# Row normalisations of a four-layer graph network, batched by two windows, with deeper rings for the rows that wait

## The chip, the cores and the metric

The kernel runs on one core of a Trainium2 chip. The metric is device time in microseconds (us) of one execution, the median of several runs.

## The reference

50,000 node rows of 128 floats pass through four residual blocks; 25,000 edges, sorted by destination, connect them. Each block starts with a row normalisation and a ReLU:

```python
def _layernorm(x, axis=-1, eps=1e-05):
    m = jnp.mean(x, axis=axis, keepdims=True)
    v = jnp.var(x, axis=axis, keepdims=True)
    return (x - m) / jnp.sqrt(v + eps)
...
    h = jnp.maximum(_layernorm(x, axis=-1), 0.0)
    x = x + _L0_gnn_ref(h, edge_index, L0_gnn_W, L0_gnn_b)
    h = jnp.maximum(_layernorm(x, axis=-1), 0.0)
    x = x + _L1_gnn_ref(h, edge_attr_128, src, dst, L1_gnn_Wq, ...)
    h = jnp.maximum(_layernorm(x, axis=-1), 0.0)
    x = x + _L2_gnn_ref(h, edge_index, edge_type_4, edge_weight, ...)
    h = jnp.maximum(_layernorm(x, axis=-1), 0.0)
    x = x + _L3_gnn_ref(h, edge_index, L3_gnn_W1, ...)
    return x
```

L0 is three graph convolutions, L1 three hops of edge attention (scores, a softmax over each destination's edges, values), L2 two relational convolutions, L3 five layers with batch normalisation. The change touches only the four row normalisations.

## The kernel before

**Tiling.** The unit is a window: a tile of 128 partitions by 512 numbers, which is 4 slots of 128 rows. There are 49 windows of rows that are the destination of an edge slot (`EW = 49`, "own" or edge windows) and 49 windows of the other rows ("plain" windows, the last with 84 partitions). The program is a sequence of stages (`nc.Block`), each with five hand-written instruction streams: PE, DVE, ACT, POOL and SP, which meet through counting semaphores. A stream is executed in the order in which the code writes it. A stage ends with a barrier.

**A normalisation** has five steps, all helpers. `ln_measure` (DVE): one `bn_stats` per 128 numbers of a row, so 4 per window and 8 for a pair (an edge window and a plain window), then 6 small operations on 4 or 8 columns, which end in the variance (`ve`). `ln_root` (ACT): one square root on those columns (`sq`). `ln_factors` (DVE): a reciprocal and one more small operation, in `arrange` two (`nb`). `ln_apply` (ACT): 4 activations per window that scale, shift and clip the rows (`no`). A DMA then stores them. Batch `q` uses buffer `q % 2` of each small array.

**Where it is used.** The loop variable `w` runs over the 49 windows and each stream handles older windows further down its iteration.

- `arrange`, the first long stage: POOL gathers an edge window (4 indirect DMAs), SP loads a plain window, DVE builds one-hot masks for PE (`count`, then `vacant`, then `choose`/`picked`, each a loop of 49) and after every third window calls `ln_step(q)`: measure batch `q`, then make the factors of batch `q - 1`. A batch is one pair. ACT normalises it and SP stores it. SP's stream is: five loads; then for `q = 0..48`: `store(q)` (waits for `no`), `load(q + 5)`; then a broadcast of a long line (`SHI`, 4.8 MB), which the second `choose`/`picked` loop needs; then the remaining loads. In that second loop batches of two edge windows are normalised and POOL scatters them to DRAM, 4 indirect DMAs per window. The plain tiles (and later these windows) live in a ring of 7 (`RZ`), the gathered ones in a ring of 5 (`RE`).
- `gcn_pass`, layer 2: in iteration `w` DVE scans window `w`, adds the residual of `w-2`, makes the factors of `w-3` and measures `w-2`. ACT evacuates window `w`, applies `w-3`, roots `w-2`.
- `attention_values`, hop 2: in iteration `w` DVE multiplies window `w`, scans `w-1` (a product with a carry along the window), adds the residual of `w-2`, measures `w-2`, makes the factors of `w-3`. PE transposes what was scanned. ACT's iteration `w` waits for the transposed window `w` (`tr`), which comes after the scan in DVE's iteration `w+1`. It then evacuates it (`last_values`, which the residual needs), roots `w-1`, applies `w-2`, stores `w-3`.
- `relation_pass`, layer 1: DVE multiplies four times per window (`typed`), adds residuals, scans, makes the factors of `w-4` and measures `w-3` last.

Of the kernel before, what the change touches and what calls it, by code (L numbers as in the profile page):

```python
# [11 lines left out]
P = 128  # L12
N = 50000
E = 25000
J = 4
# [398 lines left out]
def ln_measure(nc, v, m, s, q, tiles):  # L414
# [13 lines left out]
    mean2, diff, sq = (st[:, 48 + 8 * c:48 + 8 * c + k].unsqueeze(2) for c in range(3))  # L428
# [17 lines left out]
def ln_factors(nc, v, m, s, q, k, dis=None):  # L446
# [3 lines left out]
    after(v, s["no"], q - 1)  # L450
# [5 lines left out]
    nc.vector.scalar_tensor_tensor(out=nb.unsqueeze(2), in0=m.lnst[q % 2][:, 48:48 + k].unsqueeze(2), scalar=-0.5,  # L456
# [12 lines left out]
def ln_buffers(m):  # L469


    m.lnst = [m.wide[:, 0:72], m.wide[:, 72:144]]
    m.lnve = [m.wide[:, 144:152], m.wide[:, 152:160]]
    m.lnrs = [m.wide[:, 160:168], m.wide[:, 168:176]]
    m.lnnb = [m.wide[:, 176:184], m.wide[:, 184:192]]
# [11 lines left out]
def arrange(nc, m):  # L487

    RE, RZ, RH = 5, 7, 7
    GROUP, GROUPS = 98, 4  # L490
    pair = lambda k: tile(m, k, 2).rearrange("p (j f) -> p j f", j=J)
    xe, zb = [pair(25 + 2 * k) for k in range(RE)], [pair(35 + 2 * k) for k in range(RZ)]
# [17 lines left out]
    m.iota2, m.iotac, m.iotap = m.bias_row[:].bitcast(BF16), m.wide[:, 192:388].bitcast(BF16), m.wide[:, 388:392]  # L510
# [4 lines left out]
    with semaphores(nc, "arr", names) as s, nc.Block() as block:  # L515
        ge, se = ([s[f"{n}{k}"] for k in range(RE)] for n in ("ge", "se"))
        lz, fz, sc = ([s[f"{n}{k}"] for k in range(RZ)] for n in ("lz", "fz", "sc"))
        BATCHES = EW + (EW + 1) // 2

        def batch(q):  # L520

            if q < EW:
                return [(xe[q % RE], P), (zb[q % RZ], parts(EW + q))]
            return [(zb[(PW + v) % RZ], P) for v in range(2 * (q - EW), min(2 * (q - EW) + 2, EW))]

        @block.sync
        def _(sp):
# [10 lines left out]
            def store(q):  # L538
                p = parts(EW + q)
                sp.wait_ge(s["no"], q + 1)  # L540
# [15 lines left out]
            for z in range(EW + 5, PW + EW):  # L556
                load(z)
# [5 lines left out]
        def _(pool):  # L563
# [17 lines left out]
            for v in range(EW):  # L581
                z = PW + v
                pool.wait_ge(s["no"], EW + v // 2 + 1)
# [70 lines left out]
        def _(v):  # L654
# [22 lines left out]
            def ln_step(q):  # L677
                for x in range(q, q + 1 if q < BATCHES else q):
                    tiles = batch(x)
                    if x < EW:  # L680
                        v.wait_ge(ge[x % RE], 16 * J * (x // RE + 1))
                        v.wait_ge(lz[x % RZ], 16 * (x // RZ + 1))
                    else:
                        for i in range(len(tiles)):
                            z = PW + 2 * (x - EW) + i
                            v.wait_ge(lz[z % RZ], 16 * (z // RZ + 1))
                    ln_measure(nc, v, m, s, x, [(y[:, :, 0:P], p) for y, p in tiles])
                if q >= 1:
                    ln_factors(nc, v, m, s, q - 1, J * len(batch(q - 1)),
                               m.dis_n[:, (q - 1) * 2 * J:q * 2 * J] if q - 1 < EW else None)  # L690
# [68 lines left out]
            for w in range(EW):  # L759
                vacant(w)  # L760
                if w % 3 == 2:
# [7 lines left out]
            for w in range(EW):  # L769
# [3 lines left out]
                if w % 3 == 2:  # L773
                    ln_step(q)
                    q += 1
            while q < EW:
# [68 lines left out]
def gcn_pass(nc, m, layer, table, dest):  # L845
# [5 lines left out]
    R, RX, RO = 3, 5, 4  # L851
# [4 lines left out]
    xe, xp = [t(k) for k in range(27, 32)], [t(k) for k in range(32, 37)]  # L856
# [4 lines left out]
    names = ("w ld0 ld1 ld2 lp0 lp1 lp2 g0 g1 g2 to tp tg sc na hs hp py pp t1 ho hq st0 st1 st2 st3 sq0 sq1 sq2 sq3 "  # L861
             "lx0 lx1 lx2 lx3 lx4 lz0 lz1 lz2 lz3 lz4 sx0 sx1 sx2 sx3 sx4 xe xp bs ba ve sq rc nb no")
    with semaphores(nc, "gcn", names) as s, nc.Block() as block:
# [83 lines left out]
        def _(v):  # L947
# [23 lines left out]
            def measure(w):  # L971
# [3 lines left out]
                ln_measure(nc, v, m, s, w, [(jview(xe[x]), P), (jview(xp[x]), parts(EW + w))])  # L975

            for w in range(EW + 3):
# [13 lines left out]
                if final and w >= 3:  # L991
                    ln_factors(nc, v, m, s, w - 3, 2 * J)
# [1010 lines left out]
```

## Time and profile before

| | us |
|---|---|
| median of 3 runs | 6682.37 (6681.62 to 6684.08) |
| the profiled execution, its own time | 6678.3 |
| its span | 6676.6 |

| engine | busy us | share of the span |
|---|---|---|
| PE (matmul) | 4561.3 | 68% |
| DVE | 4942.5 | 74% |
| POOL | 3254.6 | 49% |
| ACT | 3028.1 | 45% |

No engine is busy throughout, since each stage has a limit of its own, so the page's totals do not tell what a change to one stage is worth. What decides is the steady state of the stage: which instruction waits last in a window's cycle. The stages in which row normalisations run are `arrange` (about 60 to 843 us of the span), `gcn_pass` layer 2 (about 1391 to 1810), `attention_values` hop 2 (about 2910 to 3130) and `relation_pass` layer 1 (about 3610 to 4080).

### The profile page before, as it was taken

What the parts mean: (1) busy time and instruction counts of PE and PEld (TensorE: products, weight loads), DVE (VectorE), ACT (ScalarE), POOL (GpSimd) and SP (SyncE); (2) the same over time, 40 slices, a digit from 0 to 9 for tenths busy, and PEclk for the clock granted to TensorE, in tenths of its full rate; (3) what the DMA queues carried; (4) which work ended last, traced back from release to release, by engine and by line L of the source; (5) the groups of instructions that cost most, each with busy time, mean ns of one, the idle gap of its engine ahead of it and who ended that gap; (6) DMA issues with size and microseconds to landing.
All of it is one profiled execution on the core that took longest, in us unless ns stands there. A gap on an engine that the chain in (4) does not pass through costs nothing. (4 is left out here: it accounts for less than half of the span.)

```text
span 6676.6 us, 80314 instructions
## 1 busy us (share of the span) xinstructions
PE 4561.3 (68%) x21659; PEld 2796.4 (42%) x21659; DVE 4942.5 (74%) x11084; ACT 3028.1 (45%) x6119; POOL 3254.6 (49%) x3345
## 2 busy tenths in 40 slices
PE   3554567866597887955998996686776877768000
PEld 1123356755443433422776664344444444434000
DVE  8997767779867667687556997877877878777443
ACT  2333334434443434445333553376766867667000
POOL 3334766754372552711554444607246072460777
PEclk7555689988898999977999998999999999999555
DMA  4544388879753544545445776676676766658444
GB/s 158 172 153 147 110 248 272 263 252 290 247 155 99 151 115 135 156 120 175 151 152 174 246 248 196 191 248 206 209 228 188 253 207 211 223 185 240 153 153 145
DMA packets 1092815, 1272.49 MB, mean 191 GB/s; under 512 B 138248, under 2 KB 696325, under 8 KB 1092052
## 3 DMA queue, kind: packets, MB, share of 16 engines
q1 hardware_dynamic: 825262, 841.06, 38.8%
q0 software_dynamic: 119168, 259.73, 14.9%
q10 hardware_dynamic: 147946, 166.58, 7.0%
q8 instruction: 187, 3.06, 0.2%
q14 instruction: 252, 2.06, 0.1%
HBM read 751.05 MB, written 525.91 MB: 191 GB/s over the span
## 5 line engine op out<-in xcount | busy, mean ns | idle before, releaser
L828 POOL DMA_INDIRECT pool<-HA,src x1568 | 1516.7, 967 | 1685.1 <-POOLq L55 1085.3
L88 PE MATMUL ps<-ident,pool 128*128 128x128 f32 (+1 forms) x5684 | 893.7, 286 | 622.3 <-DVE pool L1786 238.3
L88 PEld LDWEIGHTS ps<-ident,pool 128*128 128x128 f32 (+1 forms) x5684 | 684.6, 146 | 1160.8 <-issue 862.7
L835 DVE TENSOR_TENSOR_SCAN ps<-keep,ps 128x512 f32<-128x512 bf16 x392 | 506.3, 1292 | 531.1 <-ACT ps L1736 271.1
L464 ACT ACTIVATE pool<-pool,wide 128x128 f32<-128x128 f32 x1568 | 627.1, 480 | 243.2 <-DVE wide L456 228.9
L828 POOL DMA_INDIRECT pool<-HB,src x392 | 406.2, 1036 | 471.0 <-PE ps L1473 176.9
L828 POOL DMA_INDIRECT pool<-HC,src_c x392 | 379.4, 968 | 418.6 <-POOLq L55 299.8
L1908 PE MATMUL ps<-pool,w_sb 128*128 128x512 f32 x980 | 518.8, 613 | 64.0 <-DMA w_sb<-in_L_gnn_W_dram 47.4
L1953 POOL DMA_INDIRECT pool<-XZ,perm x392 | 384.9, 982 | 295.3 <-PEq L1941 176.2
L1524 DVE TENSOR_TENSOR pool<-pool,ps 128x512 f32<-128x512 f32 x392 | 266.6, 681 | 257.0 <-PE ps L1436 256.4
L1444 PE MATMUL ps<-pool 128*128 128x512 f32 x784 | 403.3, 597 | 31.4 <-DVE pool L835 31.4
L1892 ACT ACTIVATE pool<-pool,shift,scale 128x512 f32<-128x512 f32 x490 | 394.3, 805 | 47.2 <-DMA pool<-Z 37.6
L1925 DVE BATCH_NORM_STATS2 stats<-pool 128x6 f32<-128x512 f32 x490 | 339.3, 692 | 74.7 <-ACT pool L1898 66.4
L1915 PEld LDWEIGHTS ps<-ident,pool 128*128 128x128 f32 x1960 | 244.6, 141 | 253.7 <-issue 139.2
L423 DVE BATCH_NORM_STATS2 wide<-pool 128x6 f32<-128x128 f32 x1568 | 324.4, 278 | 35.2 <-issue 33.5
L1736 ACT ACTIVATE ps<-ps,shift,scale 128x512 f32<-128x512 f32 x392 | 287.4, 757 | 112.7 <-PE ps L88 90.1
L1931 DVE COPY pool<-ps 128x512 f32<-128x512 f32 x490 | 329.4, 674 | 0.0
L841 DVE SCALAR_TENSOR_TENSOR ps<-keep,ps 128x512 f32<-128x512 bf16 x147 | 102.4, 696 | 305.3 <-PE ps L1097 305.3
L573 POOL DMA_INDIRECT pool<-in_x_dram,perm x196 | 188.3, 961 | 275.0 <-DMA XH<-pool 228.5
L1703 PE MATMUL ps<-pool,w_sb 128*128 128x512 f32 (+1 forms) x490 | 294.0, 686 | 25.0 <-ACT pool L1751 24.7
L1898 ACT ACTIVATE pool<-ps 128x512 f32<-128x512 f32 x490 | 290.5, 593 | 11.1 <-PE ps L1908 8.5
L1915 PE MATMUL ps<-ident,pool 128*128 128x128 f32 x1960 | 293.1, 273 | 0.0
(316 smaller groups left out, 10622.6 us busy)
## 6 DMA issues: line engine op xcount, KB each, us to landing
pool<-HA SPq DMA_DIRECT2D x728, 256.0 KB, 2.6
HA<-pool SPq DMA_DIRECT2D x388, 256.0 KB, 2.6
HA<-pool ACTq DMA_DIRECT2D x340, 256.0 KB, 2.8
Z<-pool SPq DMA_DIRECT2D x240, 256.0 KB
pool<-Z SPq DMA_DIRECT2D x240, 256.0 KB
XH<-pool SPq DMA_DIRECT2D x97, 512.0 KB, 3.8
pool<-XH SPq DMA_DIRECT2D x194, 256.0 KB, 4.9
HB<-pool ACTq DMA_DIRECT2D x194, 256.0 KB, 3.1
```

Of the source, the lines that this page charges most:

```text
L88: t = nc.tensor.transpose(out[:, j * p:(j + 1) * p], tile[:p, j * P:(j + 1) * P], ident[:p, :p])
L423: ins = nc.vector.bn_stats(st[:p, c:c + 6], x[:p, j, :])
L464: r = nc.scalar.activation(y[:p, j, :], x[:p, j, :], ACT.Relu, bias=m.lnnb[q % 2][:p, c:c + 1], scale=m.lnrs[q % 2][:p, c:c + 1])
L828: pool.indirect_dma_start(out=out[:, j, :], out_offset=None, in_=table, in_offset=bass.IndirectOffsetOnAxis(ap=cols[:, w * J + j:w * J + j ...
L835: return nc.vector.tensor_tensor_scan(out, m.keep[:, w * WIN:(w + 1) * WIN], x, 0.0 if before is None else before[:, WIN - 1:WIN], ALU.mul ...
L1444: nc.tensor.matmul(bM[w % 2][:], w4[r], mr[r], start=(r == 0), stop=(r == J - 1), skip_group_check=True).then_inc(s["mm"], 1)
L1892: nc.scalar.activation(act_t[i % 3][:, 0:c], x[:, 0:c], ACT.Relu, bias=m.shift[:], scale=m.scale[:]).then_inc(s["a"], 1)
L1908: nc.tensor.matmul(bS[i % 4][:, 0:c], m.w_sb[:], act_t[i % 3][:, 0:c], start=True, stop=True).then_inc(s["pz"], 1)
L1915: x = nc.tensor.transpose(bY[k % 4][:p, j * P:(j + 1) * P], yT[k % 4][:, j * p:(j + 1) * p], m.ident[:])
L1925: nc.vector.bn_stats(m.stats[:, w * 6:w * 6 + 6], yT[i % 4][:, 0:c]).then_inc(s["bs"], 1)
L1931: nc.vector.tensor_copy(ho[k % RO][:p], bY[k % 4][:p]).then_inc(s["hv"], 1)
L1953: pool.indirect_dma_start(out=xz[u][:p, j, :], out_offset=None, in_=m.XZ, in_offset=bass.IndirectOffsetOnAxis(ap=m.perm[:p, w * J + j:w * ...
```

## The change

The small operations are done once for two windows. `bn_stats` of the first window of a batch is issued in its own iteration without the small operations, those of both windows follow the second. `lnst` and its companions get twice the columns (`ln_buffers`), and two constants of `arrange` that lay behind them move to other tiles. What holds rows until they can be normalised gets more buffers: pairs in `gcn_pass` from 5 to 8, in `relation_pass` from 7 to 9, windows in `attention_values` from 4 to 7.

In `arrange` a batch is two pairs, `ln_step` is called after every sixth window, 25 batches take the place of 49, and `BATCHES` falls from 74 to 50. The second part keeps its 25 batches of two edge windows. The gather ring goes from 5 to 6, the ring of plain tiles from 7 to 6, and SP's stream starts with four loads and pairs `store(q)` with `load(q + 4)`.

In the three other stages the batch is windows `2b` and `2b+1`. The factors of batch `b` are made in DVE's iteration `2b+4` (`gcn_pass` and `attention_values`, in both ahead of the measurement) or `2b+5` (`relation_pass`). ACT roots a batch in every second iteration, after it has applied an older window. In `attention_values` the order of root and apply within ACT's iteration is turned round, and the factors move from behind the measurement to ahead of it. Each stage's loops run one iteration longer where needed.

```diff
-def ln_measure(nc, v, m, s, q, tiles):
+def ln_measure(nc, v, m, s, q, tiles, first=0, last=True):
     st = m.lnst[q % 2]
-    k = len(tiles) * J
-    after(v, s["nb"], q - 1)
+    k = (first + len(tiles)) * J
+    if first == 0:
+        after(v, s["nb"], q - 1)
     for i, (x, p) in enumerate(tiles):
         for j in range(J):
-            c = 6 * (J * i + j)
+            c = 6 * (J * (first + i) + j)
             ins = nc.vector.bn_stats(st[:p, c:c + 6], x[:p, j, :])
+    if not last:
+        return
...
 def arrange(nc, m):
-    RE, RZ, RH = 5, 7, 7
+    RE, RZ, RH = 6, 6, 7
...
-        BATCHES = EW + (EW + 1) // 2
+        FIRST = (EW + 1) // 2
+        BATCHES = 2 * FIRST
...
             def store(q):
                 p = parts(EW + q)
-                sp.wait_ge(s["no"], q + 1)
+                sp.wait_ge(s["no"], q // 2 + 1)
...
-            for z in range(5):
+            for z in range(4):
                 load(z)
             for q in range(EW):
-                if q == 15:
+                if q == 14:
...
                 store(q)
-                load(q + 5)
+                load(q + 4)
...
-                if w % 3 == 2:
+                if w % 6 == 5:
                     ln_step(q)
                     q += 1
...
 def gcn_pass
-    R, RX, RO = 3, 5, 4
+    R, RX, RO = 3, 8, 4
...
-                if final and w >= 3:
-                    ln_factors(nc, v, m, s, w - 3, 2 * J)
+                if final and w >= 4 and w % 2 == 0:
+                    ln_factors(nc, v, m, s, (w - 4) // 2, 2 * J * min(2, EW - (w - 4)), w - 6)
                 if final and 2 <= w < EW + 2:
                     measure(w - 2)
...
-            lag = 3 if final else 2
+            lag = 4 if final else 2
...
-                if final and 2 <= w < EW + 2:
-                    ln_root(nc, act, m, s, w - 2, 2 * J)
+                if final and (3 <= w < EW + 2 and w % 2 == 1 or w == EW + 1):
+                    ln_root(nc, act, m, s, (w - 2) // 2, 2 * J * (2 if w % 2 else 1))
...
 def attention_values  (DVE)
                 if final and w >= 2:
                     residual(w - 2)
-                    v.wait_ge(s["xe"], w - 1)
-                    ln_measure(nc, v, m, s, w - 2, [(jview(xe[(w - 2) % 4]), P)])
-                    if w >= 3:
-                        ln_factors(nc, v, m, s, w - 3, J)
+                    if w >= 4 and w % 2 == 0:
+                        factors((w - 4) // 2)
+                    measure(w - 2)
...
 (ACT)
-                    last_values(t1[u], w).then_inc(s["t1"], 1)
-                    if w >= 1:
-                        ln_root(nc, act, m, s, w - 1, J)
-                    if w >= 2:
-                        normal(w - 2)
-                    if w >= 3:
-                        store(w - 3)
+                    if w < EW:
+                        after(act, s["xe"], w - 1)
+                        last_values(t1[u], w).then_inc(s["t1"], 1)
+                    if 4 <= w < EW + 4:
+                        normal(w - 4)
+                    if 3 <= w < EW + 2 and w % 2 == 1 or w == EW + 1:
+                        ln_root(nc, act, m, s, (w - 2) // 2, J * (2 if w % 2 else 1))
+                    if w >= 5:
+                        store(w - 5)
...
 def relation_pass  (DVE)
-                if final and 4 <= w < EW + 4:
-                    ln_factors(nc, v, m, s, w - 4, 2 * J)
+                if final and w >= 5 and w % 2 == 1:
+                    ln_factors(nc, v, m, s, (w - 5) // 2, 2 * J * min(2, EW - (w - 5)), w - 7)
                 if final and 3 <= w < EW + 3:
                     measure(w - 3)
```

How the instructions stand. First DVE in `attention_values` hop 2, one window of the kernel before: multiply (`ps,pool`), scan (`keep,pool`), residual (`pool<-pool`), statistics, six small operations, then reciprocal and last factor operation.

```order
4425 L1289 TENSOR_TENSOR pool<-ps,pool 128x512
4426 L835 SCALAR_TENSOR_TENSOR pool<-keep,pool 128x512
4427 L1282 TENSOR_TENSOR pool<-pool 128x512
4428 L423 BN_STATS wide<-pool 128x6 x4
4429 L429 TENSOR_TENSOR wide<-wide 128x4
4430 L430 TENSOR_TENSOR wide<-wide 128x4
4431 L431 TENSOR_TENSOR wide<-wide 128x4
4432 L433 TENSOR_TENSOR wide<-wide 128x4
4433 L434 TENSOR_SCALAR wide<-wide 128x4
4434 L437 SCALAR_TENSOR_TENSOR wide<-wide 128x4
4435 L451 RECIPROCAL wide<-wide 128x4
4436 L456 SCALAR_TENSOR_TENSOR wide<-wide 128x4
```

The same place of the changed kernel, from the small operations of an odd iteration through the whole even iteration behind it (L1303 multiplies, L1289 adds the residual, L455 and L460 are the factors).

```order
3927 L433 TENSOR_TENSOR wide<-wide 128x8
3928 L434 TENSOR_TENSOR wide<-wide 128x8
3929 L435 TENSOR_TENSOR wide<-wide 128x8
3930 L437 TENSOR_TENSOR wide<-wide 128x8
3931 L438 TENSOR_SCALAR wide<-wide 128x8
3932 L441 SCALAR_TENSOR_TENSOR wide<-wide 128x8
3933 L1303 TENSOR_TENSOR pool<-ps,pool 128x512
3934 L841 SCALAR_TENSOR_TENSOR pool<-keep,pool 128x512
3935 L1289 TENSOR_TENSOR pool<-pool 128x512
3936 L455 RECIPROCAL wide<-wide 128x8
3937 L460 SCALAR_TENSOR_TENSOR wide<-wide 128x8
3938 L425 BN_STATS wide<-pool 128x6 x4
```

The factors now stand one iteration's multiply, scan and residual behind the last variance operation of their batch, instead of a whole iteration and more.

ACT in the same stage, two iterations before: evacuation (`ps,ends`), root (`wide<-wide`), apply (`pool,wide`), store.

```order
1761 L1317 ACTIVATE pool<-ps,ends 128x128 x4
1762 L443 ACTIVATE wide<-wide 128x4
1763 L464 ACTIVATE pool<-pool,wide 128x128 x4
1764 L1313 DMA HA<-pool 128x4x128
1765 L1317 ACTIVATE pool<-ps,ends 128x128 x4
1766 L443 ACTIVATE wide<-wide 128x4
1767 L464 ACTIVATE pool<-pool,wide 128x128 x4
```

And of the changed kernel:

```order
1672 L1329 ACTIVATE pool<-ps,ends 128x128 x4
1673 L468 ACTIVATE pool<-pool,wide 128x128 x4
1674 L447 ACTIVATE wide<-wide 128x8
1675 L1325 DMA HA<-pool 128x4x128
1676 L1329 ACTIVATE pool<-ps,ends 128x128 x4
1677 L468 ACTIVATE pool<-pool,wide 128x128 x4
1678 L1325 DMA HA<-pool 128x4x128
```

The root stands in every second iteration, and behind the four activations of the apply.

SP at the start of `arrange`, before (`pool<-in_x_dram` loads a plain tile, the two `XH<-pool` store a pair):

```order
29 L534 DMA pool<-in_x_dram 128x4x128 x5
30 L541 DMA XH<-pool 128x4x256
31 L542 DMA XH<-pool 128x1024
32 L534 DMA pool<-in_x_dram 128x4x128
33 L541 DMA XH<-pool 128x4x256
34 L542 DMA XH<-pool 128x1024
```

And of the changed kernel:

```order
29 L542 DMA pool<-in_x_dram 128x4x128 x4
30 L549 DMA XH<-pool 128x4x256
31 L550 DMA XH<-pool 128x1024
32 L542 DMA pool<-in_x_dram 128x4x128
33 L549 DMA XH<-pool 128x4x256
34 L550 DMA XH<-pool 128x1024
```

One load fewer runs ahead of the stores, and a load is still issued only behind the store ahead of it, which now waits for a batch of two pairs.

## Rows read from the trace of the kernel before

**Rows 1.** Stretch of attention_values hop 2: length, busy us (count) of PE, PEld, DVE, ACT, POOL, clock, DMA share, GB/s
```profile
3010.00:3060.00 50.00, 23.91 (x66) 9.99 (x66) 48.05 (x171) 34.10 (x103) 0.00 (x0) 0.73 0.61 181
```

**Rows 2.** Timeline there: start us, duration us, engine, line, operation [idle before <-releaser]
```profile
3047.48 0.67 DVE L1282 TENSOR_TENSOR pool<-pool 128x512 f32<-128x512 f32 x1
...
3047.62 1.11 PE L88 MATMUL ps<-ident,pool 128*128 128x128 f32 x4 [1.58 <-DVE pool L835]
...
3048.77 1.14 ACT L1317 ACTIVATE pool<-ps,ends 128x128 f32<-128x128 f32 x4 [1.32 <-PE ps L88]
3049.09 0.17 DVE L429 TENSOR_TENSOR wide<-wide 128x4 f32<-128x4 f32 x1
...
3049.92 0.20 ACT L443 ACTIVATE wide<-wide 128x4 f32<-128x4 f32 x1
...
3050.09 0.69 DVE L1289 TENSOR_TENSOR pool<-ps,pool 128x512 f32<-128x512 f32 x1
3050.20 0.49 ACT L464 ACTIVATE pool<-pool,wide 128x128 f32<-128x128 f32 x1
...
3050.60 1.25 ACT L464 ACTIVATE pool<-pool,wide 128x128 f32<-128x128 f32 x3
...
3052.03 0.66 PE L88 MATMUL ps<-ident,pool 128*128 128x128 f32 x4 [1.59 <-DVE pool L835]
```

**Rows 3.** Timeline of DVE in arrange, the count loop
```profile
97.10 1.65 DVE L423 BATCH_NORM_STATS2 wide<-pool 128x6 f32<-128x128 f32 x8
...
100.04 0.25 DVE L695 TENSOR_SCALAR pool<-bias_row,pool 128x128 bf16<-128x128 bf16 x1
...
105.09 1.64 DVE L423 BATCH_NORM_STATS2 wide<-pool 128x6 f32<-128x128 f32 x8
```

**Rows 4.** Timeline in arrange, the first picked loop: factors, apply, load, next step
```profile
486.43 0.17 DVE L456 SCALAR_TENSOR_TENSOR wide<-wide 128x8 f32<-128x8 f32 x1
...
486.63 3.19 ACT L464 ACTIVATE pool<-pool,wide 128x128 f32<-128x128 f32 x8 [0.31 <-DVE wide L456]
...
490.81 0.70 SPq L534 DMA_DIRECT2D pool<-in_x_dram  x1
...
493.12 1.64 DVE L423 BATCH_NORM_STATS2 wide<-pool 128x6 f32<-128x128 f32 x8
```

**Rows 5.** The line of the plain loads, L534: DMA issue to landing
```profile
DMA to landing us min/median/max: 2.9/4.1/5.7
```

**Rows 6.** The line L704, four per window of the vacant loop: ns, first and last start
```profile
L704 DVE TENSOR_SCALAR pool<-wide,pool x196: 312/328/419, 212.5 to 386.7; 128x196 bf16<-128x196 bf16 x196
```

**Rows 7.** Timeline from step 47 of arrange to the first scatter
```profile
539.88 1.64 DVE L423 BATCH_NORM_STATS2 wide<-pool 128x6 f32<-128x128 f32 x8
...
555.66 1.61 SPq L555 DMA_DIRECT2D pool<-SHI  x1
...
588.61 3.19 ACT L464 ACTIVATE pool<-pool,wide 128x128 f32<-128x128 f32 x8
...
592.71 1.01 POOL L586 DMA_INDIRECT XH<-pool,perm  x1 [66.80 <-ACT pool L464]
```

**Rows 8.** The line L586, POOL's 196 scatters: ns min/median/max, first and last start
```profile
L586 POOL DMA_INDIRECT XH<-pool,perm x196: 972/972/1072, 592.7 to 842.3; - x196
```

**Rows 9.** Timeline of DVE in the second picked loop, two steps
```profile
643.41 1.64 DVE L423 BATCH_NORM_STATS2 wide<-pool 128x6 f32<-128x128 f32 x8 [2.28 <-issue]
...
653.07 1.65 DVE L423 BATCH_NORM_STATS2 wide<-pool 128x6 f32<-128x128 f32 x8 [0.96 <-issue]
```

**Rows 10.** One stretch of gcn_pass layer 2, columns as in rows 1
```profile
1560.00:1580.00 20.00, 13.26 (x81) 10.96 (x82) 19.07 (x64) 9.41 (x25) 9.55 (x10) 0.91 0.97 291
```

**Rows 11.** The line L964 of gcn_pass layer 2, once per window
```profile
L964 DVE SCALAR_TENSOR_TENSOR pool<-ps,pool x49: 675/681/690, 1413.4 to 1800.2; 128x512 f32<-128x512 f32 x48, 84x512 f32<-84x512 f32 x1
```

**Rows 12.** Waits of gcn_pass layer 2, 1420 to 1800: us, times, longest
```profile
DVE ps L835 <- PE ps L940: 14.1, 25, 0.9
```

**Rows 13.** Timeline of relation_pass layer 1: the second typed multiply
```profile
3814.09 0.69 DVE L1524 TENSOR_TENSOR pool<-pool,ps 128x512 f32<-128x512 f32 x1 [0.82 <-PE ps L1436]
```

More of the change, by code:

```diff
@@ L427, in ln_measure @@
     e, o, ee, oo = (groups[:, :, c:c + 1] for c in (1, 4, 2, 5))
-    mean2, diff, sq = (st[:, 48 + 8 * c:48 + 8 * c + k].unsqueeze(2) for c in range(3))
+    mean2, diff, sq = (st[:, 96 + 16 * c:96 + 16 * c + k].unsqueeze(2) for c in range(3))
     nc.vector.tensor_tensor(mean2, e, o, ALU.add)
@@ L487, in arrange @@
 def arrange(nc, m):
-    RE, RZ, RH = 5, 7, 7
+    RE, RZ, RH = 6, 6, 7
     GROUP, GROUPS = 98, 4
     pair = lambda k: tile(m, k, 2).rearrange("p (j f) -> p j f", j=J)
-    xe, zb = [pair(25 + 2 * k) for k in range(RE)], [pair(35 + 2 * k) for k in range(RZ)]
+    xe, zb = [pair(25 + 2 * k) for k in range(RE)], [pair(37 + 2 * k) for k in range(RZ)]
     line = m.pool[0:GROUP, 0:ES // 2].bitcast(BF16)
@@ L517, in arrange @@
         lz, fz, sc = ([s[f"{n}{k}"] for k in range(RZ)] for n in ("lz", "fz", "sc"))
-        BATCHES = EW + (EW + 1) // 2
+        FIRST = (EW + 1) // 2
+        BATCHES = 2 * FIRST
         def batch(q):
-            if q < EW:
-                return [(xe[q % RE], P), (zb[q % RZ], parts(EW + q))]
-            return [(zb[(PW + v) % RZ], P) for v in range(2 * (q - EW), min(2 * (q - EW) + 2, EW))]
+            both = range(2 * (q % FIRST), min(2 * (q % FIRST) + 2, EW))
+            if q < FIRST:
+                return [y for w in both for y in ((xe[w % RE], P), (zb[w % RZ], parts(EW + w)))]
+            return [(zb[(PW + v) % RZ], P) for v in both]
         @block.sync
@@ L679, in ln_step @@
                     tiles = batch(x)
[L680 to L686, printed above, removed]
+                    for w in range(2 * (x % FIRST), min(2 * (x % FIRST) + 2, EW)):
+                        z = w if x < FIRST else PW + w
+                        if x < FIRST:
+                            v.wait_ge(ge[w % RE], 16 * J * (w // RE + 1))
+                        v.wait_ge(lz[z % RZ], 16 * (z // RZ + 1))
                     ln_measure(nc, v, m, s, x, [(y[:, :, 0:P], p) for y, p in tiles])
                 if q >= 1:
-                    ln_factors(nc, v, m, s, q - 1, J * len(batch(q - 1)),
-                               m.dis_n[:, (q - 1) * 2 * J:q * 2 * J] if q - 1 < EW else None)
+                    ln_factors(nc, v, m, s, q - 1, J * len(batch(q - 1)), q - 2,
+                               m.dis_n[:, (q - 1) * 4 * J:(q - 1) * 4 * J + J * len(batch(q - 1))] if q - 1 < FIRST else None)
             def count(w):
@@ L772, in _ @@
                 picked(w, 0, klo, res1)
[L773 removed]
+                if w % 6 == 5:
                     ln_step(q)
                     q += 1
[L776 removed]
+            while q < FIRST:
                 ln_step(q)
@@ L974, in measure @@
                 v.wait_ge(s["xe"], w + 1)
-                ln_measure(nc, v, m, s, w, [(jview(xe[x]), P), (jview(xp[x]), parts(EW + w))])
-            for w in range(EW + 3):
+                ln_measure(nc, v, m, s, w // 2, [(jview(xe[x]), P), (jview(xp[x]), parts(EW + w))], 2 * (w % 2), w % 2 == 1 or w == EW - 1)
+            for w in range(EW + 4 if final else EW + 3):
                 if w < EW:
@@ L1230, in attention_values @@
     mv, sc, ho = [t(0), t(1)], [t(2), t(3), t(4)], [t(6), t(7), t(14)]
-    xe, t1 = [t(k) for k in range(8, 12)], [t(12), t(13)]
+    RX = 7
+    xe, t1 = [t(k) for k in (8, 9, 10, 11, 15, 16, 17)], [t(12), t(13)]
     bA, bT = m.ps[0:3], m.ps[3:5]
@@ L1253, in _ @@
                 keep_rows(EW - 1)
-                for x in range(4):
-                    sp.wait_ge(sx[x], len(range(x, EW, 4)) * 16)
+                for x in range(RX):
+                    sp.wait_ge(sx[x], len(range(x, EW, RX)) * 16)
         @block.tensor
@@ L1342, in _ @@
                         store(w - 1)
-            if final:
-                ln_root(nc, act, m, s, EW - 1, J)
-                normal(EW - 2)
-                store(EW - 3)
-                normal(EW - 1)
-                store(EW - 2)
-            store(EW - 1)
+            if not final:
+                store(EW - 1)
             for u in range(3):
@@ L1606, in relu @@
                 nc.scalar.activation(ho[u], bY[:], ACT.Relu).then_inc(s["ho"], 1)
-            lag = 4 if final else 3
-            after_plain = 5 if final else 2
+            lag = 5 if final else 3
+            after_plain = 6 if final else 2
             def gathered(w):
@@ L1637, in _ @@
                     plain_relu(w - 1)
-                if final and 4 <= w < EW + 4:
-                    normed(w - 4)
-                if final and 3 <= w < EW + 3:
-                    ln_root(nc, act, m, s, w - 3, 2 * J)
+                if final and 5 <= w < EW + 5:
+                    normed(w - 5)
+                if final and (4 <= w < EW + 3 and w % 2 == 0 or w == EW + 2):
+                    ln_root(nc, act, m, s, (w - 3) // 2, 2 * J * (1 if w % 2 else 2))
                 if 0 <= w - lag - 1 < EW:
```

84 lines of the change are left out of this document (44 added, 40 removed).

## The prediction

> **What bounds the kernel now.** I read the slices of the page first (which stages exist), then the busy time by stretch for the four stages that normalise rows, then the timeline of one window's cycle in each, looking at what DVE, which runs the small operations, waits for.
>
> In attention_values hop 2 DVE is busy 48.05 of 50 us [rows 1]: it sets the cycle of 4.41 us (52.03 less 47.62, the starts of two transposes, [rows 2]). In gcn_pass layer 2 DVE is busy 19.07 of 20 us [rows 10], at a mean cycle of (1800.2 - 1413.4) / 48 = 8.06 us [rows 11]. DMA is busy 0.97 of the time there, and DVE waits for PE 25 times, 14.1 us in all [rows 12]. In relation_pass layer 1 DVE waits 0.82 us per window for PE [rows 13]. In the first part of arrange DVE has no gap; in its second part POOL's 196 scatters follow each other every (842.3 - 592.7) / 195 = 1.28 us [rows 8], and DVE idles ahead of each step [rows 9].
>
> So where DVE is the limit, fewer small operations are worth their length. But the change also moves who waits for whom, and two of these places now end in a wait.
>
> **The change part by part. Small operations.** A set costs 50.09 - 49.09 = 1.00 us at 4 columns [rows 2] and 100.04 - 97.10 - 1.65 = 1.29 us less about 0.03 for the end of the statistics, 1.26, at 8 columns in arrange, where it has one more [rows 3]. Twice the columns cost little: the operations of 4 columns and of 8 both take 0.16 to 0.17 us. I take 0.1 us for a whole set (between 0 and 0.2).
>
> **attention_values: a new wait.** DVE's even iteration `2b+4` is: multiply, scan of window `2b+3`, residual, factors of batch `b`. The factors need the root, and ACT takes the root of batch `b` in its iteration `2b+3`, which begins only when PE has transposed window `2b+3`, that is after the scan that DVE has just done. Before, the root that DVE needed was an iteration older. From the start of the transposes at 47.62, just behind the scan, to ACT's evacuation at 48.77 is 1.15 us; that takes 1.14; the apply of an older window, now ahead of the root, takes 50.60 + 1.25 - 50.20 = 1.65; the root 0.20 [rows 2]. Sum 4.14 us. With transposes of 0.66 in place of 1.11 us it is 3.7. DVE's residual ends at 48.15, 0.53 us behind 47.62. So DVE stands idle 3.2 to 3.6 us in each even iteration, and behind it waits its whole stream, the statistics of this window and the next multiply, for which PE and then ACT wait in turn. No second cover exists: nothing else stands in DVE's queue. A pair of windows takes 8.82 us now; it loses one set less the growth, 0.9, and gains 3.4: 2.5 more, between 2.2 and 2.8. There are 23 such pairs: 57 us (51 to 64), and one more apply at the end of the stage, 1.7. The longer ring of rows helps nothing, since its loads were not late. Together +60 us (50 to 68).
>
> A rule speaks for the other sign here. By the Trainium skill, Perfetto Trace Analysis, "Optimizing Scalar/DVE Operations", each DVE operation on SBUF has a fixed cost of about 60 ns and grouping helps where the engine is saturated. The trace agrees on the fixed cost (twice the columns, the same 0.17 us), and by that rule alone this stage would lose 0.9 x 23 = 21 us. It is rival A.
>
> **arrange, first part: loads behind stores.** SP issues the load of pair `2q+3`, which step `q+1` measures, only behind the store of pair `2q-1`, whose factors are made in step `q`. Before, that load was issued four steps early. So from the start of step `q` to the start of step `q+1` at least this passes. Statistics of 16 and arithmetic up to the last factor operation: 2 x 1.68 + 1.2 = 4.6 us [rows 3]. Two pairs on ACT: 0.2 + 2 x 3.19 = 6.6 [rows 4]. ACT ends at 489.82 and the load behind the store starts at 490.81, 0.99 later; it takes 0.70 to issue, then comes another store of 0.96: the second load starts after 2.65 [rows 4]. It lands 4.1 us later in the median and 5.7 at most [rows 5]. Sum 18.0 to 19.6; I take 18.7, since four stores of 0.5 MB now leave in one burst.
>
> DVE's own work between steps is 2 x 7.99 - 1.16 = 14.8 us in the count loop (105.09 - 97.10, [rows 3]), (386.7 - 212.5) / 49 x 6 - 1.16 = 20.2 in the vacant loop [rows 6], and 2 x (539.88 - 493.12) / 5 - 1.16 = 17.5 in the first picked loop [rows 4, 7]. So count stalls 3.9 us (3.2 to 4.8) at 6 steps, 23 us (19 to 29); vacant never, its own work covers the loads, with 0.6 to 2.2 us to spare; picked 1.2 (0.5 to 2.1) at 7 steps, 8 us (3 to 15). Against it stand 24 sets saved, 30 us, less 2 for growth, and 1.65 of statistics that come later: -29.6 at the last step of the loop (47 before, 23 now).
>
> Behind the loop there is no cover. Step 24 needs a load behind the apply of step 23: 4.6 + 6.6 + 0.99 + 4.1 = 16.3 us. Step 25 needs one behind the apply of step 24: 2.9 + 6.6 + 0.99 + 4.1 = 14.6. Then its factors, one pair on ACT, the last store and the long line's issue: 2.9 + 0.2 + 3.19 + 1.5 = 7.8. That is 38.7 us where 555.66 - 539.88 = 15.8 pass now [rows 7]: +22.9 (20.5 to 26). All later work of the stage hangs on the long line, so the first part gives -29.6 + 31 + 22.9 = +24 us (13 to 41). POOL's gathers, with 6 slots for 5, stay ahead.
>
> **arrange, second part: the ring of 6.** Step `b` measures windows `2b`, `2b+1` and then makes the factors of the two before, which POOL scatters. The load of `2b+1` reuses the slot of `2b-5`, before that of `2b-6`. From the end of a scatter to the statistics it lets start: window 8's 4 scatters end at 592.7 + 35 x 1.28 + 0.97 = 638.4 and the step starts at 643.41, 5.0 us; the next pair gives 4.5 [rows 8, 9]. Statistics to the end of ACT's work 6.1 (1.68 + 1.2 + 0.2 + 3.19, less rounding), and 592.71 - 591.80 = 0.9 to POOL [rows 7]. Sum 11.5 to 12.0, where POOL has its own work for 10.2 + 0.3: at the ring of 7 it had 5.1 us more and never waited. It now falls 1.0 to 1.5 us short at every second pair: 12 times, +12 us (5 to 20). arrange together +36 us (18 to 61).
>
> **gcn_pass.** Root, apply and factors stay in an order in which nobody waits: the root is due a half cycle before its factors. DVE's own cycle falls by half a set, 8.06 to 7.55. But 25 of 47 windows already wait for PE [rows 12], at a granted clock of 0.91 [rows 10], a mix of its two levels; those keep their length. (22 windows x 0.5 = 11 us gained, and DMA at 0.97 leaves little more.) One more apply at the end costs 3.2. I take -9 (-27 if every window gains, +4).
>
> **relation_pass.** The first typed multiply waits for PE's order anyway and the second idles 0.82 us [rows 13]. That idle time hides the set, and grows: 0, and 3 for the last apply (0 to 5).
>
> **The sum.** +36 - 9 + 60 + 3 = +90 us on the profiled execution's own 6678.3: 6768. That execution lies 4 us under the median of 6682.37, so 6772.
>
> **Rivals.** A, the count of operations decides: no new wait, arrange -28, gcn -25, values -21 + 2: about -72, 6610. For it speaks DVE at 96% [rows 1]; against it the order of root and factors, from which no wait follows only if ACT could start before the scan. B, the wait in attention_values as forecast, but the loads in arrange land in time: -28 - 9 + 60 + 3 = +26, 6708. For it: loads are short beside a step; it decides if a load's path is under 14.8 us instead of 18, and the tail would need 16 us less than I add up. C, arrange as forecast, but ACT gets through without holding DVE: +36 - 9 - 19 + 3 = +11, 6693; it would need an idle ACT whose apply is not ahead of the root. D, both waits and gaps in PE that cost clock, and slower bursts: beyond 6815.
>
> **How the numbers follow.** Forecast 0.78, A 0.03, B 0.09, C 0.04, D 0.06. All low ends and all high ends together reach from 6723 to 6820; B lies at 6708. I give 6708 to 6815, which leaves out A, C and most of D. About 0.2% (13 us) is what a measurement of this kernel tells from no change. Slower: 0.94; within 0.2%: 0.03, the half of C that falls there and a little of B; faster: 0.03.
>
> **What would show it.** In attention_values, DVE's factors would stand behind an idle time of 3.2 to 3.6 us released by ACT's root, in every second window, and a pair would take 11.1 to 11.7 us. In arrange, DVE's first `bn_stats` of a step would follow idle time in count and none in vacant, the long line's issue would come at 569 to 597 instead of 555.66, and POOL would wait for ACT at every second pair. gcn's cycle would be 7.6 to 7.9 us, relation's unchanged with a longer idle ahead of typed. The forecast is wrong if DVE shows no wait for the root, or if line issue and last scatter come earlier than before.

## The result, and the profile after

| | before | changed |
|---|---|---|
| median of 4 runs, us | 6683.23 (6681.62 to 6684.51) | 6779.5 (6771.57 to 6782.66) |
| span of the profiled execution, us | 6676.6 | 6780.8 |
| DVE busy, us (share) | 4942.5 (74%) | 4838.0 (71%) |

The ratio is 1.0143, 95% interval 1.0128 to 1.0158: 1.4% slower. DVE does 105 us less work and the program takes 104 us longer. What was removed was busy time, what was added is idle time.

**attention_values hop 2.** The timeline of one even iteration and what leads to it. As in [rows 2] a row is start, duration, engine, line, operation, and in brackets the idle time ahead of it and who ended it. L1329 is the evacuation, L468 the apply, L447 the root, L455 and L460 the factors.

```profile
3077.54 0.67 DVE L1289 TENSOR_TENSOR pool<-pool 128x512 f32<-128x512 f32 x1
...
3077.68 1.11 PE L88 MATMUL ps<-ident,pool 128*128 128x128 f32 x4 [1.32 <-DVE pool L841]
...
3078.83 0.37 ACT L1329 ACTIVATE pool<-ps,ends 128x128 f32<-128x128 f32 x1 [1.48 <-PE ps L88]
...
3079.84 1.65 ACT L468 ACTIVATE pool<-pool,wide 128x128 f32<-128x128 f32 x4
3081.38 0.20 ACT L447 ACTIVATE wide<-wide 128x8 f32<-128x8 f32 x1
3081.62 0.20 DVE L455 RECIPROCAL wide<-wide 128x8 f32<-128x8 f32 x1 [3.41 <-ACT wide L447]
3081.86 0.17 DVE L460 SCALAR_TENSOR_TENSOR wide<-wide 128x8 f32<-128x8 f32 x1
3081.94 0.87 DVE L425 BATCH_NORM_STATS2 wide<-pool 128x6 f32<-128x128 f32 x4
3082.72 0.67 DVE L1303 TENSOR_TENSOR pool<-ps,pool 128x512 f32<-128x512 f32 x1
```

DVE is done with the residual at 3078.21 (3077.54 and 0.67 us) and stands until the root has been taken; the factors begin 3.94 us behind the start of the transposes. Here the transposes took 1.11 us. Where they took 0.66, as at 3067.02, the idle time is 2.96 us:

```profile
3070.51 0.20 DVE L455 RECIPROCAL wide<-wide 128x8 f32<-128x8 f32 x1 [2.96 <-ACT wide L447]
```

A stretch of 50 us (columns as in [rows 1]) shows DVE busy 35.44 us where it was 48.05:

```profile
3070.00:3120.00 50.00, 23.74 (x54) 10.67 (x54) 35.44 (x108) 23.49 (x75) 0.00 (x0) 0.63 0.49 139
```

The whole hop, by the residual's first and last start (L1282 before):

```profile
L1282 DVE TENSOR_TENSOR pool<-pool x49: 665/666/691, 2911.0 to 3120.0; 128x512 f32<-128x512 f32 x49
```

```profile
L1289 DVE TENSOR_TENSOR pool<-pool x49: 665/666/693, 2960.9 to 3217.9; 128x512 f32<-128x512 f32 x49
```

That is 209.0 us before and 257.0 now: +48.0.

**arrange, first part.** One step of the count loop, with SP's queue. L549 and L550 are the two stores of a pair, L542 is a load:

```profile
133.03 3.19 DVE L425 BATCH_NORM_STATS2 wide<-pool 128x6 f32<-128x128 f32 x16 [6.12 <-DMA pool<-in_x_dram]
...
137.76 6.26 ACT L468 ACTIVATE pool<-pool,wide 128x128 f32<-128x128 f32 x16 [0.37 <-DVE wide L460]
144.04 0.36 SPq L549 DMA_DIRECT2D XH<-pool  x1
144.45 0.51 SPq L550 DMA_DIRECT2D XH<-pool  x1
145.00 0.70 SPq L542 DMA_DIRECT2D pool<-in_x_dram  x1
145.75 1.25 SPq L549 DMA_DIRECT2D XH<-pool  x1
147.03 0.68 SPq L550 DMA_DIRECT2D XH<-pool  x1
...
147.75 1.03 SPq L542 DMA_DIRECT2D pool<-in_x_dram  x1
```

The next step's statistics start at 153.53, after 6.35 us of idle time. So a step takes 20.5 us from start to start: 10.99 to the end of ACT's work, 3.73 until the second load is issued, 5.78 until it is used. In the four other profiles whose kernels have the same `arrange` such a step takes 20.0 to 20.6 us. The list of waits (us in all, times, longest) for DVE from 60 to 640 us:

```profile
DVE wide L425 <- DMA pool<-in_x_dram: 71.9, 16, 11.1
DVE pool L719 <- DMA pool<-SHI: 18.9, 1, 18.9
DVE wide L425 <- issue: 9.7, 1, 9.7
```

Behind the loop, from the start of step 23 to the issue of the long line (L563) and on to the first scatter:

```profile
563.17 3.19 DVE L425 BATCH_NORM_STATS2 wide<-pool 128x6 f32<-128x128 f32 x16 [4.09 <-DMA pool<-in_x_dram]
...
579.18 1.64 DVE L425 BATCH_NORM_STATS2 wide<-pool 128x6 f32<-128x128 f32 x8 [9.72 <-issue]
...
593.95 1.65 DVE L425 BATCH_NORM_STATS2 wide<-pool 128x6 f32<-128x128 f32 x8 [11.12 <-DMA pool<-in_x_dram]
...
601.90 1.19 SPq L563 DMA_DIRECT2D pool<-SHI  x1
...
638.27 1.01 POOL L594 DMA_INDIRECT XH<-pool,perm  x1 [77.93 <-ACT pool L468]
```

The line's issue moved from 555.66 to 601.90: +46.2 us. In the four other profiles with the same `arrange` it stands at 596.8 to 601.4, so +41 to +46.

**arrange, second part.** POOL's scatters, and its waits from 640 to 930 us:

```profile
L594 POOL DMA_INDIRECT XH<-pool,perm x196: 972/976/1073, 638.3 to 905.3; - x196
```

```profile
POOL XH L594 <- ACT pool L468: 17.0, 12, 2.3
```

267.0 us where [rows 8] have 249.6: +17.4, which is the 12 waits for ACT.

**gcn_pass and relation_pass.** The line of [rows 11] in its new place, then the wait of [rows 12] from 1470 to 1870 us, then the typed multiplies of relation_pass (both layers) now and in the kernel before:

```profile
L970 DVE SCALAR_TENSOR_TENSOR pool<-ps,pool x49: 672/680/701, 1476.8 to 1846.1; 128x512 f32<-128x512 f32 x48, 84x512 f32<-84x512 f32 x1
```

```profile
DVE ps L841 <- PE ps L946: 29.1, 23, 2.2
```

```profile
L1533 DVE TENSOR_TENSOR pool<-pool,ps x392: 660/687/698, 3244.9 to 4151.4; 128x512 f32<-128x512 f32 x196
its engine sat idle before it (us, times) until:
  PE ps L1445: 286.4, 200
```

```profile
L1524 DVE TENSOR_TENSOR pool<-pool,ps x392: 660/687/700, 3143.6 to 4049.5; 128x512 f32<-128x512 f32 x196
its engine sat idle before it (us, times) until:
  PE ps L1436: 256.4, 157
```

gcn_pass layer 2 takes 369.3 us for 386.8: -17.5, a cycle of 7.69 us. relation_pass takes 906.5 for 905.9: DVE's saved work turned into 30 us more waiting for PE. (Both figures are for the two layers together; of layer 1, the one that changed, the wait grew from 40.0 to 69.1 us.)

**The sum of the spans' difference**, 104.2 us: line issue +46.2, scatters +17.4, gcn_pass -17.5, attention_values hop 2 +48.0, relation_pass +0.6. The remaining 9.5 lie in the joints: the longer ends of gcn_pass (+2.1) and attention_values (+3.4), and small differences elsewhere (-0.6, +0.4, +1.9, +2.3). The last of these is the tail of the program behind the typed multiplies. It is almost untouched by any edit, and it took 2611 to 2629 us in the ten profiles of this case, so a sum of one profile is uncertain by some us.

### The profile page after: what moved, and what is told of

The parts are those of the page before. It is cut to its first block and busy times, and to the rows that moved or that the text cites. A ratio compares the mean times of both kernels' runs of the same rounds, so it can differ in the third digit from the quotient of the medians.

```text
span 6780.8 us, 79207 instructions
## 1 busy us (share of the span) xinstructions
PE 4575.9 (67%) x21659; PEld 2803.9 (41%) x21659; DVE 4838.0 (71%) x10292; ACT 3001.2 (44%) x6023; POOL 3256.3 (48%) x3345
## 3 DMA queue, kind: packets, MB, share of 16 engines
q0 software_dynamic: 119168, 259.73, 14.8%
## 5 line engine op out<-in xcount | busy, mean ns | idle before, releaser
L468 ACT ACTIVATE pool<-pool,wide 128x128 f32<-128x128 f32 x1568 | 623.4, 482 | 122.3 <-DVE wide L460 102.9
L1533 DVE TENSOR_TENSOR pool<-pool,ps 128x512 f32<-128x512 f32 x392 | 266.5, 681 | 286.4 <-PE ps L1445 286.4
L447 ACT ACTIVATE wide<-wide 128x16 f32<-128x16 f32 (+1 forms) x125 | 26.2, 210 | 650.9 <-DVE wide L441 650.9
```

Of the source, the lines that this page charges most:

```text
L468: r = nc.scalar.activation(y[:p, j, :], x[:p, j, :], ACT.Relu, bias=m.lnnb[q % 2][:p, c:c + 1], scale=m.lnrs[q % 2][:p, c:c + 1])
```

## The experiments

Each kernel is compared with the kernel before, run beside it on the same chip. That kernel took 6663.58 us beside the first four and 6662.05 beside the last four, 0.3% less than on the first chip, so ratios are compared, not times. One thousandth is 6.7 us. The changed kernel stands at 1.0143.

### The root ahead of the apply

```diff
+                    if 3 <= w < EW + 2 and w % 2 == 1 or w == EW + 1:
+                        ln_root(nc, act, m, s, (w - 2) // 2, ...)
                     if 4 <= w < EW + 4:
                         normal(w - 4)
-                    if 3 <= w < EW + 2 and w % 2 == 1 or w == EW + 1:
-                        ln_root(nc, act, m, s, (w - 2) // 2, ...)
```

> The changed kernel with one edit in attention_values hop 2: ACT takes the root before the apply instead of behind it. Theory (DVE's factors wait for ACT's chain of evacuation, apply and root): the apply of 1.65 us leaves the chain, so DVE's idle time ahead of the factors falls from 3.4 to about 1.75 us, a pair of windows takes 9.45 us instead of 11.1, and 23 pairs give 38 us: 6741 us against 6779.5 of the changed kernel. Rival (the stage became longer because the statistics and the wider small operations now sit in two different iterations, ACT's order does not matter): no change, 6779.

Measured: 6722.4 us, ratio 1.0084 (1.0068 to 1.0101), that is -39 us. The wait, in the changed kernel and then in this one (list of waits of the hop):

```profile
DVE wide L455 <- ACT wide L447: 77.6, 25, 3.4
```

```profile
DVE wide L455 <- ACT wide L447: 43.0, 25, 2.9
```

From 3.10 us each to 1.72 in the mean, and the hop from 257.0 to 223.9 us: 33 of the 39 us. ACT's chain between scan and factors is what DVE waits for. The rival, for which ACT's order did not matter, falls.

### The factors one iteration later

```diff
-                    if w >= 4 and w % 2 == 0:
-                        factors((w - 4) // 2)
+                    if w >= 5 and w % 2 == 1:
+                        factors((w - 5) // 2)
                     measure(w - 2)
...
-                    if 4 <= w < EW + 4:
-                        normal(w - 4)
+                    if 5 <= w < EW + 5:
+                        normal(w - 5)
...
```

(ACT's loop is one iteration longer, and its store stands one window later too.)

> The changed kernel with the factors of a batch in attention_values made one iteration later (2b+5, an odd one) and ACT applying five windows behind instead of four. Theory: the root is then an iteration old when it is needed, no wait is left, and only the saving of grouped operations stays: a pair takes 8.0 us instead of 11.1, 23 pairs give -71 us, one more apply at the end +1.7: 6710 us, and the stage is about 20 us shorter than in the kernel before. Rival (PE's transposes and ACT's evacuation, which the residual needs, bound the pair as soon as the wait is gone): a pair stays at 8.8 or above, -50 us, 6730 us.

Measured: 6685.95 us, ratio 1.0032 (1.0022 to 1.0042), -74 us. The wait and the residual's line:

```profile
DVE wide L455 <- ACT wide L447: 2.6, 3, 1.6
```

```profile
L1289 DVE TENSOR_TENSOR pool<-pool x49: 664/665/691, 2951.2 to 3133.8; 128x512 f32<-128x512 f32 x49
```

182.6 us: 26.4 less than before the change. With the wait gone, grouping pays what it removes, and slightly more than I had counted: 26.4 / 24 = 1.10 us a pair for 0.9. Part of the difference is in the rows above: where no small operation follows them, four `bn_stats` give way to the next operation after 0.78 us (3081.94 to 3082.72) and not after 0.91 (3048.18 to 3049.09 in the kernel before). PE and ACT did not become the bound, so that rival falls too.

### arrange: loads ahead of the stores

```diff
-            for z in range(4):
+            for z in range(5):
                 load(z)
...
+                load(q + 5)
                 store(q)
-                load(q + 4)
```

> The changed kernel with one edit in arrange: SP issues load(q + 5) ahead of store(q) instead of load(q + 4) behind it, with five loads at the start; rings and batches stay. Theory (DVE's steps wait for loads queued behind the stores of the batch before): the 15 waits of 60.8 us in all ahead of the statistics vanish, and the end of the first part (38.7 us from the start of step 23 to the issue of the long line) shrinks by about 9 us: -70 us, 6710 us, line issue at about 532 us of the span instead of 601.9. Rival one (loads are late because four stores of 0.5 MB leave in one burst and the transfers crowd each other): the waits only halve, -35 us, 6745. Rival two (the gathers with their ring bound the step): no change.

Measured: 6694.05 us, ratio 1.0047 (1.003 to 1.0064), -64 us. The long line is issued at 537.96 instead of 601.90, with the same rings and batches. In the loops two steps stand idle, for 1.42 and 1.36 us, and the profile puts neither down to a load; the one long wait for a load that is left is in the end of the part:

```profile
522.64 1.64 DVE L425 BATCH_NORM_STATS2 wide<-pool 128x6 f32<-128x128 f32 x8 [8.13 <-DMA pool<-in_x_dram]
```

The order of SP's queue is the cause, not the gathers (rival two). Rival one, crowded transfers, expected half of the gain and did not get it, but it names something real. The loads' time to landing, here and (second fence) in the changed kernel:

```profile
DMA to landing us min/median/max: 2.9/3.1/22.4
```

```profile
DMA to landing us min/median/max: 4.2/4.4/4.6
```

A load that is not issued right behind stores lands 1.3 us sooner. (In the changed kernel the profile shows a landing only for the first load of a batch, in the steps looked at; the second, which sets the step, takes 5.78 us to its use.) (The line came at 538, not at 532: each load now waits until the store ahead of it has left its slot free, and the last four of these turns, about 5.6 us each, end the part.)

### arrange: a signal for each pair

```diff
                     for i, (x, p) in enumerate(batch(q - 1)):
                         r = ln_apply(...)
+                        if q - 1 < FIRST and i % 2 == 1:
+                            r.then_inc(s["no"], 1)
...
-                sp.wait_ge(s["no"], q // 2 + 1)
+                sp.wait_ge(s["no"], q + 1)
```

> The changed kernel with one edit in arrange: in the first part ACT signals the rows as done after each pair, not once for the batch of two; loads stay behind the stores. Theory (a step waits for the chain apply, store, load, and the second load of a batch is issued 3.7 us behind the end of ACT's work because two stores and the first load stand ahead of it in SP's queue): the first pair's store and load then leave 3.1 us earlier, while ACT works on the second pair, so only 1.0 us lies between the end of ACT's work and the second load. 2.7 us less per waiting step: count steps 17.6 us instead of 20.3, 6 of them 16 us; the first picked loop 19 us; the end of the part 6 us. -42 us in all, 6737 us against 6779.5 of the changed kernel. Rival one (the time from a load's issue to its landing is what is long, whenever it is issued): the waits stay, -6 us, 6774. Rival two (ring or gathers bound the step): no change.

Measured: 6720.57 us, ratio 1.0086 (1.0069 to 1.0103), -38 us; line issue at 559.2, 42.7 earlier. A step of the count loop and SP's queue:

```profile
127.24 3.19 DVE L425 BATCH_NORM_STATS2 wide<-pool 128x6 f32<-128x128 f32 x16 [3.29 <-DMA pool<-in_x_dram]
...
132.01 6.27 ACT L468 ACTIVATE pool<-pool,wide 128x128 f32<-128x128 f32 x16 [0.37 <-DVE wide L460]
...
136.19 0.70 SPq L542 DMA_DIRECT2D pool<-in_x_dram  x1
...
139.26 0.74 SPq L542 DMA_DIRECT2D pool<-in_x_dram  x1
...
144.75 3.18 DVE L425 BATCH_NORM_STATS2 wide<-pool 128x6 f32<-128x128 f32 x16 [3.33 <-DMA pool<-in_x_dram]
```

17.5 us a step, and 0.98 us from the end of ACT's work to the second load, as the theory has it. The load still takes 5.49 us to its use, since two stores are issued just ahead of it.

### The kernel before with a ring of 6

```diff
-    RE, RZ, RH = 5, 7, 7
+    RE, RZ, RH = 5, 6, 7
...
-                load(q + 5)
+                load(q + 4)
```

(And four loads at the start instead of five.)

> The kernel before with only its ring of plain tiles in arrange cut from 7 to 6 and four loads ahead instead of five; batches stay one pair. Theory (the second part's loss comes from the ring alone): the first part keeps its length, since a load still has two steps of time there, and POOL waits 1.4 us for ACT at every second pair of the second part: +17 us (12 to 20), 6700 us against 6683 of the kernel before, scatters over 267 us instead of 250. Rival (the second part became longer because of the wider statistics buffers and another alignment of steps): no change, 6683.

Measured: 6680.89 us, ratio 1.0026 (1.0016 to 1.0036), +17 us. The scatters:

```profile
L586 POOL DMA_INDIRECT XH<-pool,perm x196: 971/972/1097, 595.1 to 854.3; - x196
```

259.2 us, 9.6 more than with the ring of 7, and POOL waits for ACT 10 times in it, 8.3 us in all; the line came 3 us later. Batches of one pair, and still the second part grows: the ring is the cause. The size is less exact: the same second part took 258.1 to 267.0 us in the seven profiles that have the changed kernel's arrange in it, up to the ring, so +8.5 to +17.4: the changed kernel's own profile is the high end and ring6 lies near the low one.

### gcn_pass and relation_pass put back

In both the pass is that of the kernel before (one pair a batch, its ring, ACT one window less behind); the diff is the reverse of the one shown ahead.

> The changed kernel with gcn_pass as it was before (a batch of one pair, five pairs of rows, ACT three windows behind); all else stays changed. Theory: the grouping is worth half a set per window where DVE is the limit, and the trace gives 387 less 369 us for the pass, less 2 for the longer end: +15 us, 6795 us against 6779.5. Rival (the pass became shorter by the chip's own variation of clock and DMA, or by its neighbours): +0, 6780.

Measured: 6769.39 us, ratio 1.0158 (1.0141 to 1.0175). The pass took 384.4 us (L970 from 1463.4 to 1847.8) where the kernels with the grouped pass took 369.2 to 372.8. The +10 us in the time cannot be told from nothing, since the intervals of the two ratios overlap; the trace of the pass settles it: grouping gains 12 to 15 us there.

> The changed kernel with relation_pass as it was before; all else stays changed. Theory: DVE's typed multiplies wait for PE in every window, so grouped small operations bring nothing, and the longer end costs 0 to 3 us: -1 us, 6778 us. Rival (the small operations lie on the path in this pass too, and grouping saves half a set of 1.26 us per window): +27 us, 6806.

Measured: 6758.11 us, ratio 1.0139 (1.0122 to 1.0156), -3 us, which cannot be told from nothing; 905.5 us from the first to the last typed multiply. DVE's wait for PE in it fell back from 286.4 to 255.8 us (256.4 in the kernel before). The rival's +27 is excluded: nothing was gained in this pass.

### All of it together

```diff
         lz, fz, sc = ([s[f"{n}{k}"] for k in range(RZ)] for n in ("lz", "fz", "sc"))
+        R2 = RZ + RE
+        late = [zb[(PW + k) % RZ] for k in range(RZ)] + xe
+        ll, lc = ([s[f"{n}{k}"] for k in range(R2)] for n in ("ll", "lc"))
...
-                return [(zb[(PW + v) % RZ], P) for v in both]
+                return [(late[v % R2], P) for v in both]
```

(With `load`, the waits and the scatters of the second part on `late` and its semaphores, and the edits of v_late, a_loads and a_signal.)

> The changed kernel with all that the earlier runs point to: in attention_values the factors one iteration later; in arrange load(q + 5) ahead of store(q), one signal per pair, and in the second part a ring of 12 (the 6 plain slots and the 6 slots of the gathered pairs, which are free by then) instead of 6. Theory: -74 us from attention_values and -64 from arrange's loads, as measured, another -10 from the end of the first part, and -12 from the ring, where POOL's scatters then follow each other every 1.28 us again: -160 us against the changed kernel, ratio to the kernel before about 0.990, 6620 us where the kernel before takes 6683. Rival (the gains overlap, because a shorter first part only waits longer for the long line or the gathers): ratio 0.994 to 0.997.

Measured: 6607.83 us, ratio 0.9917 (0.9901 to 0.9934). It is 0.8% faster than the kernel before and 2.2% faster than the changed one. The line is issued at 532.4, and the second part runs at POOL's own pace (250.1 us from 568.6 to 818.7) with no wait for ACT:

```profile
POOL XH L603 <- issue: 58.5, 192, 0.3
POOL XH L603 <- DMA XH<-pool,perm: 0.9, 3, 0.3
```

-151 us of the -160 expected, a difference within the interval of the ratio (0.0016, 11 us). By the traces of the stages nothing is missing: the line comes 69.5 us earlier for 74, the second part is 16.9 us shorter for 12, and the hop takes 182.8 us, 74.2 less. The 4.5 us short of 74 are in the end of the first part: the turns of load, store and wait for the slot bound it there, whether a signal comes for each pair or not, so that edit added 6 us to the loads' gain instead of 10. The rival, gains that overlap (0.994 to 0.997), is excluded.

## Where the prediction held and where it missed, point by point

The forecast was 6772 us, slower; measured 6779.5. Its sum of +90 on the profiled execution's own time stands against +104 there and +96 in the medians. The mechanisms are the ones forecast. The sizes are less exact: `arrange`'s first part cost 22 us more than its term and its second part 5 more, attention_values 9 less, and gcn_pass gained 6 more than forecast. These errors partly cancel, and that the total is only 14 us off (7.5 between 6779.5 and 6772) is in part luck.

- **attention_values, the wait.** Forecast 3.2 to 3.6 us in every even iteration, released by ACT's root; the rows show 2.96 to 3.42 in the steady state, 3.10 in the mean of 25. Chain of 4.14 from the start of the transposes; measured 3.94. v_root_first took the apply off the chain: 3.41 became 1.90 and 2.96 became 1.44, so it had cost 1.5 us there and not 1.65 (in the mean of all 25, 1.72 were left and 1.38 gone). v_late took the rest. Rival C, ACT getting through without holding DVE, is out.
- **attention_values, the sum.** Forecast +60, measured +48.0 in the hop and +3.4 at its end. Both terms of a pair were taken a little against the change: wait 3.1 for 3.4, set 1.10 for 0.9. So a pair costs 2.0, not 2.5, and there are 24 pairs, not 23.
- **arrange, the path of a step.** This is the term that was mis-sized: 18.7 taken, 20.5 measured (20.0 to 20.6 in the other profiles), outside the 18.0 to 19.6 given. ACT's end came as forecast (10.99 for 11.2). The second load was issued 3.73 us behind it, not 2.65: the stores of the second pair took 1.25 and 0.68 us to issue where those of the first took 0.36 and 0.51. And from its issue to its use passed 5.78, where the forecast took the median of 4.1 from loads that had one store pair ahead of them and not two. The allowance of 0.7 for the burst was too small.
- **arrange, the stalls.** Count 37.6 us for 23, picked 21.8 for 8, vacant 1.4 for 0: 60.8 for 31. In count a step waits 6.3 us and not 3.9: 1.8 more by the longer path, and 0.6 more since DVE's own work between steps is shorter than the 14.8 taken (20.50 less 6.35 is 14.15). a_loads and a_signal show that these are the loads behind the stores.
- **arrange, the end.** 38.7 forecast, 38.73 measured, by parts 16.0, 14.8 and 7.95 for 16.3, 14.6 and 7.8. Here the load that step 25 waits for goes out behind one pair's stores, as the loads of [rows 5] did, and that step's sum holds. It is the same path as in the loops, without the second load.
- **arrange, what it saves.** -29.6 forecast; +46.2 less 60.8 and 22.9 leaves -37.5. Some 5 of these 8 us are count's mask operations, below. The first part as a whole came out at +46 for +24 (41 to 46 over the profiles), at the upper end of its range, 41, or beyond it.
- **arrange, the ring.** +12 forecast (5 to 20); +17.4 in this profile, 9.6 by ring6 alone. POOL waits for ACT 12 times, as forecast, for 1.42 us each.
- **gcn_pass.** -9 forecast, about -15 measured (-17.5 in the pass, +2.1 at its end), with the cycle at 7.69 in the 7.6 to 7.9 forecast. Two things add up. DVE's own cycle fell by more than the 0.5 forecast: between the line's first and last start the pass lost 17.5 us although DVE's waits for PE grew from 14.1 to 25.0, so some 28 us of work went, 0.6 a window. And the waiting windows, taken to gain nothing, gained part of it.
- **relation_pass.** Cycle unchanged, as forecast; the idle time grew from 256 to 286 us and took up the whole saving. The 3 us for the last apply cannot be seen in the tail's variation.
- **The rivals.** A, the count of operations decides (6610), is out, but not because the Trainium skill's rule in Perfetto Trace Analysis, "Optimizing Scalar/DVE Operations", is wrong: here an operation on 16 columns takes 0.17 to 0.19 us and one on 8 columns 0.16 to 0.17 (only the reciprocal more, 0.25 and 0.20), as a fixed cost would have it, and in v_late the stage with DVE at 96% gets faster by grouping, as the rule has it. What made this change slower is when the group's result is due. B (loads in arrange in time, 6708) is out by 16 waits. D (both waits, lost clock and slower bursts, beyond 6815) has its parts: the granted clock of the stretch in the hop fell from 0.73 to 0.63, and the burst made the loads late; they stayed small enough for 6779.5.

## What to carry to other kernels

Before work of two iterations is grouped, follow the group's last input and first use through every engine: whether the result is due in the same iteration as its last input decides more than the saved operations (here 3.1 us lost against 1.1 saved a pair, and one iteration more of delay turned +48 into -26). A ring of buffers covers only as much time as its refill is issued early (with the same rings, the load ahead of the store gave 64 us): look at what stands ahead of the refill in its queue and what that waits for, and signal in units as small as the consumer can use. On an engine that waits for another in each cycle, grouping turns work into idle time and nothing else (30 us in relation_pass).

## What the runs showed of the hardware

- **A load issued right behind stores is slow to land.** 3.1 us in the median where it stands alone (a_loads), 4.1 to 4.4 with one store pair ahead of it, 5.5 to 5.8 from issue to use where two loads and two store pairs leave within 4 us (a_signal, changed kernel). The issue itself grows too: the same store takes 0.36 us as the first DMA of the burst and 1.25 as the fourth.
- **Mask operations of the count loop.** In the kernel before every third 128x392 mask took 0.42 us where the others took 0.31 to 0.32, and 12 pairs of them 5.05 us (100.04 to 105.09, [rows 3]). In the changed kernel 24 pairs took 9.46 (137.64 to 147.10), with hardly a long one. Over the whole loop of 196 masks the mean is 342 and 344 ns in the two kernels with the old `arrange` (before and ring6), 320 in the changed one, 318 in a_loads and 321 in best. The constants they read lie in another tile now, and in the changed kernel fewer transfers run beside them (DMA busy 0.40 of the time for 0.56). In best the transfers are nearly as dense as in ring6 (0.51 and 0.54) and the masks stay short, which speaks for the tile; no run moved the tile alone.
